# Last cross-attention: a separate count for the media-key transfers, and a new order of VectorE's work in a slot

## What was changed

The transfers of Kt count on semaphores of their own (`kt_in`), so that each of `q_in`, `k_in` and `kt_in` counts four transfers a pair. TensorE's unit 0 of the maxima waits for Q and K alone, and the first unit that reads media columns (`u == NT`, unit 4) waits for Kt; the wait for Kt's rest goes from unit 0 to slot 0 of the scores. ScalarE's leading parts of K and Kt wait each for the previous pair's own transfers. In VectorE's slot the rests of Q, K and Kt go ahead of the slot's maximum, where the turned maxima already stood, and `head_out` goes ahead of the other tasks (V above all).

```diff
-        q_in, k_in = ([sem(f"{n}{r}") for r in range(3)] for n in ("q_in", "k_in"))
+        q_in, k_in, kt_in = ([sem(f"{n}{r}") for r in range(3)] for n in ("q_in", "k_in", "kt_in"))
...
-        N_Q, N_K = 16 * 4, 16 * 8
+        N_DEALT = 16 * 4
...
-                        sp.dma_start(KA[r][h][own, cols].bitcast(F32), TK[own, cols].bitcast(F32)).then_inc(k_in[r], 16)
-                        sp.dma_start(KA[r][h][other, cols].bitcast(F32), TK[own, cols].bitcast(F32)).then_inc(k_in[r], 16)
+                        landed = (k_in if kind == "K" else kt_in)[r]
+                        sp.dma_start(KA[r][h][own, cols].bitcast(F32), TK[own, cols].bitcast(F32)).then_inc(landed, 16)
+                        sp.dma_start(KA[r][h][other, cols].bitcast(F32), TK[own, cols].bitcast(F32)).then_inc(landed, 16)
...
-                    if kind == "Q":
-                        act.wait_ge(q_in[before % 3], N_Q * (before // 3 + 1))
-                    else:
-                        act.wait_ge(k_in[before % 3], N_K * (before // 3 + 1))
+                    dealt = {"Q": q_in, "K": k_in, "Kt": kt_in}[kind]
+                    act.wait_ge(dealt[before % 3], N_DEALT * (before // 3 + 1))
...
                     for key in made:
-                        if key[0] == "c":
+                        if key[0] in KINDS:
+                            for h in range(2):
+                                lo(key, h)
+                        elif key[0] == "c":
                             task(key)
                     for unit in max_units(p, slot):
                         maxima(*unit)
-                    for key in made:
-                        if key[0] in KINDS:
-                            for h in range(2):
-                                lo(key, h)
-                        elif key[0] != "c":
-                            task(key)
                     if slot == 6 and p:
                         head_out(2 * p - 1)
                     if slot == 0 and p:
                         head_out(2 * p - 2)
+                    for key in made:
+                        if key[0] not in KINDS and key[0] != "c":
+                            task(key)
...
                 if slot == 0:
+                    pe.wait_ge(pj_free, PJ["Kt", p] + 1)
                     pe.wait_ge(c_in[r], 32 * (p // 3 + 1))
...
                 if u == 0:
-                    pe.wait_ge(q_in[r], N_Q * (p // 3 + 1))
-                    pe.wait_ge(k_in[r], N_K * (p // 3 + 1))
-                    pe.wait_ge(pj_free, PJ["Kt", p] + 1)
+                    pe.wait_ge(q_in[r], N_DEALT * (p // 3 + 1))
+                    pe.wait_ge(k_in[r], N_DEALT * (p // 3 + 1))
+                    pe.wait_ge(pj_free, PJ["Q", p] + 1)
+                if u == NT:
+                    pe.wait_ge(kt_in[r], N_DEALT * (p // 3 + 1))
```

## The computation

```python
x = _layernorm(x, ln_media_w, ln_media_b)
lat = _layernorm(latents, ln_lat_w, ln_lat_b)
q = lat @ Wq + bq
kv_in = jnp.concatenate([x, lat], axis=1)
kv = kv_in @ Wkv + bkv
k, v = jnp.split(kv, 2, axis=-1)
split = lambda t: t.reshape(t.shape[0], t.shape[1], HEADS, DIM_HEAD).transpose(0, 2, 1, 3)
q, k, v = (split(q), split(k), split(v))
sim = jnp.einsum('bhid,bhjd->bhij', q * scale, k)
sim = sim - jax.lax.stop_gradient(jnp.max(sim, axis=-1, keepdims=True))
attn = jax.nn.softmax(sim, axis=-1)
out = jnp.einsum('bhij,bhjd->bhid', attn, v)
...
return out @ Wout + bout
```

## Baseline

| | |
|---|---|
| time, median of 3 runs | 1181.06 us |
| the 3 runs | 1177.5, 1181.06, 1181.67 us |
| the profiled execution, its own time | 1176.93 us |
| span of its trace, first to last instruction | 1175.2 us |
| busy share of the span: TensorE (PE) | 88% |
| VectorE (DVE), ScalarE (ACT), GpSimd (POOL) | 64%, 59%, 48% |
| granted TensorE clock, mean over the span | 0.935 of full speed |
| PE busy in 100 us between 850 and 950 us | 91.81 us |

### Its profile

How to read it: one execution, slowest core, us unless ns; L and a number is a source line. 1 busy time by engine, 2 the same in 40 slices (tenths; PEclk the granted TensorE clock), 3 DMA queues, 4 the chain that set the end, 5 groups by cost and what they waited for, 6 DMA issues and landing times.

```text
span 1175.2 us, 16209 instructions
## 1 busy us (share of the span) xinstructions
PE 1029.6 (88%) x5218; PEld 800.4 (68%) x5218; DVE 748.8 (64%) x1616; ACT 694.0 (59%) x1361; POOL 567.3 (48%) x436
## 2 busy tenths in 40 slices
PE   6869999999997378888989899989999998999796
PEld 3548778888886256676768677777777776777432
DVE  5854686566566457668685767666767657662256
ACT  4335554343334436676766787866877866879453
POOL 6110220035726216666665666765667656768001
PEclk9956789999999579899999999999999999999998
DMA  6100000000001122122112222221313222220001
GB/s 223 7 1 1 1 2 1 1 1 1 1 1 36 39 63 53 40 56 56 45 41 56 59 56 62 64 54 39 78 40 78 54 52 52 58 60 1 1 0 37
DMA packets 46398, 46.13 MB, mean 39 GB/s; under 512 B 23095, under 2 KB 29163, under 8 KB 45803
## 3 DMA queue, kind: packets, MB, share of 16 engines
q1 hardware_dynamic: 46315, 45.10, 15.9%
HBM read 7.60 MB, written 1.05 MB: 7 GB/s over the span
## 4 chain that ended last, share of the span: by engine, by line
PE 72%; DVE 17%; issue 5%; ACT 3%; DMA 1%; SPq 1%; POOL 1%; POOLq 0%; DVEq 0%; ACTq 0%
PE PS L1536 68%; DVE KB L1363 4%; PE PS L1548 3%; DVE mxm L1414 3%; DVE X_ODD L1068 1%; DVE st L1057 1%; DVE X_EVEN L1068 1%; DVE Y L1068 1%; DMA QB<-crow 1%; DVE QA L1363 1%; DVE BIG L1151 1%; DVE mx L1148 1%; POOL rs L624 0%; DVE mv L1060 0%; ACT BIG L774 0%
## 5 line engine op out<-in xcount | busy, mean ns | idle before, releaser
L719 POOL TENSOR_TENSOR PLO<-BIG,PHI 128x512 fp32r<-128x512 f32 (+1 forms) x320 | 412.6, 1289 | 240.0 <-ACT PHI L1009 229.6
L1008 ACT ACTIVATE BIG<-PS 128x512 f32<-128x512 f32 (+1 forms) x320 | 191.8, 599 | 175.9 <-PE PS L1536 167.5
L1414 DVE TENSOR_REDUCE mxm<-PS 128x1 f32<-128x512 f32 x256 | 175.9, 689 | 135.9 <-PE PS L1536 133.3
L1009 ACT ACTIVATE PHI<-PS 128x512 fp32r<-128x512 f32 (+1 forms) x320 | 190.0, 594 | 0.0
L1536 PE MATMUL PS<-KA,QA 128*128 128x512 f32 (+1 forms) x512 | 142.2, 343 | 49.4 <-issue 32.1
L1536 PEld LDWEIGHTS PS<-KA,QA 128*128 128x128 f32 x512 | 89.2, 196 | 82.7 <-issue 56.0
L624 POOL TENSOR_TENSOR rs<-ve,half_neg 128x4 f32<-128x4 f32 (+1 forms) x29 | 30.4, 1047 | 233.2 <-DVE ve L1062 233.2
L1536 PE MATMUL PS<-QA,KA 128*128 128x512 f32 (+1 forms) x320 | 131.1, 410 | 3.7 <-DMA QB<-crow 3.4
L1536 PE MATMUL PS<-PHI,VLO 128*128 128x512 f32 (+1 forms) x320 | 132.1, 413 | 0.0
L1536 PE MATMUL PS<-PLO,VHI 128*128 128x512 f32 (+1 forms) x320 | 127.6, 399 | 1.0 <-POOL PLO L719 1.0
L1536 PE MATMUL PS<-QB,KB 128*128 128x512 f32 (+1 forms) x320 | 128.0, 400 | 0.0
(11 more groups left out here) (258 smaller groups left out, 2001.0 us busy)
## 6 DMA issues: line engine op xcount, KB each, us to landing
KA<-TK SPq DMA_DIRECT2D x128, 128.0 KB, 2.3
QA<-TQ SPq DMA_DIRECT2D x64, 128.0 KB, 2.3
QB<-TQ SPq DMA_DIRECT2D x64, 128.0 KB, 2.4
KA<-TK SPq DMA_DIRECT2D x128, 19.5 KB, 1.8
X_EVEN<-in_x SPq DMA_DIRECT2D x4, 256.0 KB, 3.8
VXA<-in_L_ffn_Wg SPq DMA_DIRECT2D x1, 1024.0 KB, 6.1
VXA<-in_L_ffn_Wu SPq DMA_DIRECT2D x1, 1024.0 KB, 8.0
VXA<-in_L_ffn_Wd SPq DMA_DIRECT2D x1, 1024.0 KB, 9.5
```

The costliest lines, as they stand in the source:

```text
L719: pool.tensor_tensor(PLO[0:rows, g % 4, :], PX[0:rows, g % 4, :], PHI[0:rows, g % 4, :].bitcast(F32), ALU.subtract).then_inc(rest_pool, 1)
L1008: act.activation(PX[0:rows, g % 4, :], PS[0:rows, g % 2, :], ACT.Exp, scale=SCALE_W)
L1009: act.activation(PHI[0:rows, g % 4, :], PS[0:rows, g % 2, :], ACT.Exp, scale=SCALE_W).then_inc(lead_ready, 1)
L1414: dve.tensor_reduce(mxm[:, p % 2, h, m:m + 1], PS[:, 2 + g % 2, :], AX.X, ALU.max).then_inc(mu_free, 1)
```

## A guess before measuring

The prediction took TensorE, over 90% busy, to set the pace in the last cross-attention. Gains of 27 and 7 us less 3 us of new waits made 31 us, so 1181 - 31 = 1150 us, range 1140 to 1165.

## On the chip

The edit saved 5.5% of the run time.

The kernel after took 1124.67 us in the median of 4 runs (1110.06 to 1128.55), beside 1181.37 us before: a ratio of 0.9451 with a 95% interval of 0.9358 to 0.9544.

A forecast was written before the change was run, and what follows sets the result against it.

The forecast's parts named there:

- the first maxima of a pair waited for the media keys: Slot 7, unit 0 of the maxima: TensorE waits 1.04 us for unread Kt in nearly every step; 27 of 31.4 us go.
- the second gap, the V task waiting for K's rest: Slot 5: TensorE starts 0.25 us late; with K's rest first, its bank is free about 0.7 us sooner, 7 of 9.4 us.
- The price of a gap: Last cross-attention, slots 7 and 5: gaps counted by TensorE's waits, 1.04 and 0.25 us in the step shown; 27 + 7 us gained.
- some 3 us of new waits: Last cross-attention: maxima stand 1.5 us behind a rest; ScalarE and the turned maxima's transfer lose slot 7's slack; 3 us lost.
- The sum: Last cross-attention: 27 + 7 - 3 = 31 us gained, 1181 to 1150 us.
- the idle term: TensorE's waits in the last cross-attention: 27 us for Kt, 7 us for K's rest, less 3 us of new waits.
- The feared way to a slower kernel: Maxima behind rests free two banks late; TensorE waits 1.3 us in 32 steps, 42 against 34 us, 1189 us; slower 0.05.

## Looking back

### Why the direction was right and the size too small

The main cause of the gain: TensorE paced the last cross-attention and stopped twice in nearly every step, once for a transfer of media keys that its next work did not read and once for a bank that VectorE freed late; the separate count took the first wait away, and the new order of VectorE's slot took the second and kept a new one, for the transfer of the turned maxima, from taking its place. With all of it a steady step fell from 19.05 and 18.75 us to 17.3 and 17.1 us, and the 30 steps from the second to the last turned maxima from 622.5 to 569.3 us; the count alone brought them to 592.1 us.

- **That the first maxima of a pair waited for the media keys**, which they don't read: right. With the separate count that wait is gone, and TensorE starts them 0.23 us after the matmul before, 0.14 us after the last media-key transfer was only issued. With the count alone the kernel took 1149.7 us, where it took 1181.1 before.
- **That the second gap, the V task waiting for K's rest, is a gain of its own**: right only once the first is gone. With VectorE's new order alone and the transfers counted together, TensorE came sooner to the same wait for the media keys and mostly stood there 1.56 to 1.60 us where it had stood 1.04. The transfer's landing sets that moment: with either order the wait ended 1.91 us after the last media-key transfer was issued. With the count and the new place of the head's products in, K's rest ahead of the maximum was worth 0.4 us a step (17.75 to 17.3, 17.46 to 17.1, on two chips).
- **The price of a gap: the step that failed.** The forecast took the trace's idle time, 1.04 + 0.25 = 1.29 us a step, as what a gap costs. Start to start, the first was 811.89 to 813.32 us, or 1.43 us where 0.23 is usual: 1.20 us. The matmul behind it was followed 0.31 us later and not 0.23, another 0.08. The second was 808.95 to 809.59: 0.64 less 0.23, 0.41 us. Together 1.69 us, about what the steps lost (1.75 and 1.65 us). The starts on either side of the two gaps that the rows of before leave out:

```profile
808.95 0.40 PE L1536 MATMUL PS<-PLO,VHI 128*128 128x512 f32 x1
...
811.89 0.39 PE L1536 MATMUL PS<-QB,KB 128*128 128x512 f32 x1
...
813.63 0.40 PE L1536 MATMUL PS<-PHI,VLO 77*128 77x512 f32 x1
```

A matmul of 512 columns is shown 0.39 us long, while the next one starts 0.23 us behind it, so the first 0.16 us of each gap counts as busy. Two gaps in each of 30 steps make 60 x 0.16 = 9.6 us, and the longer distance behind the first 30 x 0.08 = 2.4 us: by this estimate at most 12 of the 13.5 us of "busy" time that the stage lost with the same 2752 matmuls, beside 39.6 us of idle time; the rest stays open. The whole change with only K's rest put back behind the maximum shows it by itself: 0.24 us idle in the trace, 0.4 us a step in the time. The Trainium skill, Perfetto Trace Analysis, "Per-instruction lifecycle", says that the profiler computes a matmul's end from its size and a delay and doesn't observe it; the overlap of 0.16 us agrees.

- **That some 3 us of new waits, for maxima behind rests and for the turned maxima, would be given back: wrong for the whole change.** The wait it feared for the turned maxima's transfer is real: with the count alone TensorE stood idle about 0.3 us at the start of every second step, with count and K's rest but the head's products behind V's rest 0.4 and 0.8 us by turns, and the step was 18.0 us in both. The third part of the change, the head's products ahead of V's rest, takes nearly all of it: with everything in, the first scores of every second step still start some 0.35 us behind the matmul before and not 0.23, and after each of the few long steps (24.5 us) they still wait 1.4 us for this transfer. VectorE had stood idle there for ScalarE's leading part of V, with the head's product, a maximum and the turned maxima queued behind; turned maxima that had been reduced 1.5 us after TensorE made them were now reduced after 0.7 us. This part was worth 24.8 us of the stage once the other two were in, and the forecast gave it no term at all.
- **The sum.** Forecast were 31 us. The whole change, measured again beside its parts, gained 55.8 us (1181.1 to 1125.3). Worked out from the two traces, whose spans differ by 56.4 us (1175.2 and 1118.8): 39.6 us of idle time and 13.5 us of "busy" time in the 30 steps, and 3.8 us in the interval ahead of them (28.93 to 25.14 us between the first and the second turned maxima), whose cause stays open; 56.9 us, and what lies ahead and behind is 0.5 us longer. So the idle term was set some 9 us too low (27 + 7 - 3 against 39.6) by counting waits as left over and new ones as coming, and the 13.5 us had no term.
- **The feared way to a slower kernel**, maxima held back behind rests: with everything in, waits for maxima between 480 and 1100 us were 4.1 and 1.9 us in all in two executions, 2.4 us before. It didn't happen. VectorE's order alone was indeed slower (1199.8 us), but by a longer wait for the media keys and the lower clock that followed it.

How far the clock shares in the gain isn't settled: the granted clock of the stage was 0.98 before and 0.99 and 1.00 in two executions of the whole change, and a steady step at full clock in both, taken 30 times, makes 1.7 x 30 = 51 of the 53.1 us. By this estimate, which counts the long steps like the steady ones, about 2 us are left for it; the execution at 1.00 was not faster in the stage (571.6 us) than the one at 0.99 (569.3 us).

### What to carry to other kernels

Where one counter covers transfers that several consumers read, look at which landing ends each consumer's wait; a consumer that needs only the early ones should count them alone. Price a gap of TensorE by the starts of the matmuls on either side, less the usual distance, and not by the idle time. Before adding up two gaps of one step, ask what moment ends each: one that ends at a landing absorbs any gain ahead of it, and when it goes, the next result that must travel (here the turned maxima, behind an engine that waits in order) becomes the limit.

### What the runs showed of the hardware

With VectorE's order alone, TensorE's granted clock fell behind a wait of 1.56 us or more in over half of the steps between 690 and 1080 us, and matmuls of 512 columns then followed each other at 0.43 us instead of 0.23, the lower level of 1.2 GHz, for a few us; most such steps took 20.2 to 20.9 us where those without it took 19.05 or 18.72. With the shorter waits of the kernel before, mostly 1.04 to 1.09 us, the clock fell only once in the same stretch, at 994 us, behind a wait of 1.67 us. The Trainium skill, TensorE: Matmul & The Clock Gate, "A second HAM failure mode: psum-queue depth-cycling", says that in one kernel short idle spells which came back between groups of matmuls made the clock go back and forth between its two levels; the row of 0.57 between 785 and 789 us, and 1.00 right behind it, agrees.
